# Regrouped loads, a feed-forward's middle units in PSUM and a new instruction order in a two-layer transformer kernel

### What is the reference?

```python
def reference(x, ctx_1024, g_xattn, g_ffn, ...):
    # x, ctx_1024: 32 x 128 x 256, f32
    x = x + tanh(g_xattn[0]) * attention(layernorm(x), ctx, ctx)      # 8 heads of 32, softmax
    x = x + tanh(g_ffn[0]) * relu_ffn(layernorm(x))
    x = x + tanh(g_xattn[1]) * gated_attention(layernorm(x), ctx)     # 16 heads of 64
    x = x + tanh(g_ffn[1]) * moe(layernorm(x))
    return x

def relu_ffn(x):                                  # Win 256x64, W1, b1, W2 64x16, Wout 64x256
    s = x @ Win + bin_
    h = relu(s[..., None] * W1 + b1)              # 16 middle units for each of 64 channels
    g = (h * W2).sum(-1) + b2
    return g @ Wout + bout

def gated_attention(x, ctx):
    q = (layernorm(x) * gamma + beta) @ w_q
    k, v = split(ctx @ w_kv)
    return (softmax(q k^T / 8) v @ w_out + b_out) * tanh(gate)

def moe(h):                                       # 32 experts, top 8 of 4 groups, and 2 shared ones
    combine = grouped top-8 weights of sigmoid(h @ gate_w.T), times 2.5
    routed = sum over e of combine[e] * ((silu(h @ w_gate[e].T) * (h @ w_up[e].T)) @ w_down[e].T)
    return routed + shared expert of the same form
```

### What does the change do?

- The first loads are grouped anew. Constants, `x` and the transposed context of the first pair come in one transfer (`block0`, 1,160 floats for each partition), those of the second pair in another (`block1`, 1,024 floats). The key and the value weights come in two halves each, the context in one transfer. In the arrays that these read, the rows of a partition lie together, mostly 4 KB long.
- The feed-forward's middle units `h` lie in two PSUM banks, used in turn, where they lay in SBUF with a place for each of the eight. From the third on, `hidden` waits for the `second_sums` that read its bank. The first product and the last one move to banks 2 and 3.
- The first attention's update is written back into the bank that it came from, and the residual reads it there. The next transposed probabilities of that bank wait for the residual (`added`) instead of the update (`ov_copied`).
- The lists of all five engines are put in another order. The diff shows the loads in full, and of VectorE's and TensorE's lists the part up to the second attention; ScalarE's and GpSimd's are reordered in the same stages, and the experts' part by a few places.

```diff
@@ -73,43 +73,42 @@
         self.nc, self.a = nc, a
         self.two_banks = [ps(f"banks{i}", [P, 2 * BANK]) for i in range(4)]
         self.bank = [self.two_banks[i // 2][:, i % 2 * BANK:i % 2 * BANK + BANK] for i in range(8)]
-        self.first = sb("constants_a_and_x", [P, PACK_A_WIDTH + NB * D])
-        self.pack_a = self.first[:, 0:PACK_A_WIDTH]
-        self.xs = self.first[:, PACK_A_WIDTH:].rearrange("p (b d) -> p b d", b=NB)
+        self.blocks = [sb("block0", [P, PACK_A_WIDTH + 4 * D]), sb("block1", [P, 4 * D])]
+        self.pack_a = self.blocks[0][:, 0:PACK_A_WIDTH]
         self.pack_b = sb("constants_b", [P, sum(PACK_B.values())])
         self.tg = sb("gates_tanh", [P, 6])
         self.minus_half, self.eps = sb("minus_half", [P, NB]), sb("eps", [P, NB])
-        self.ctxT, self.cv = sb("ctxT", [P, NP, K2, 2, P]), sb("ctx", [P, NB, D])
+        self.cv = sb("ctx", [P, NB, D])
 
         self.xn, self.xb = sb("x_normed", [P, NB, D]), sb("x_plus_bias", [P, NB, D])
...
 
-    def load_first(self, sp):
-
-        sp.dma_start(self.first[:, 0:PACK_A_WIDTH + 2 * D], self.a["first"]).then_inc(self.a_loaded, 16)
-
-    def load_x(self, sp):
-        sp.dma_start(self.xs[:, 2:4, :], self.a["x"][2:4].rearrange("b p d -> p b d")).then_inc(self.x_loaded, 16)
-
-    def load_ctxT(self, sp, p):
-        sp.dma_start(self.ctxT[:, p], self.a["ctxT"][p]).then_inc(self.ctxT_loaded[p], 16)
-
-    def load_context(self, sp, p):
-        sp.dma_start(self.cv[:, 2 * p:2 * p + 2, :], self.a["ctx"][p].rearrange("p (b d) -> p b d", b=2))\
-          .then_inc(self.cv_loaded[p], 16)
+    def load_block(self, sp, p):
+
+        sp.dma_start(self.blocks[p][:], self.a[f"block{p}"][0]).then_inc(self.block_loaded[p], 16)
+
+    def load_context(self, sp):
+        sp.dma_start(self.cv[:], self.a["ctx"][0].rearrange("p (b d) -> p b d", b=NB)).then_inc(self.cv_loaded, 16)
 
     def load_more_constants(self, sp):
...
@@ -210,28 +209,27 @@
         self.raw = sb("attn_w_raw", [P, 2, self.CHUNK])
 
     def load(self, sp, c):
-        if c >= 2:
-
-            self.await_split(sp, c - 2)
+
+        self.await_split(sp, c - 2)
         if c == 2:
 
             sp.wait_ge(self.projection_ready, QUARTERS)
-        sp.dma_start(self.raw[:, c % 2, :], self.k.a["attn_w"][c]).then_inc(self.loaded[c % 2], 16)
-
-    def load_keys(self, sp, q):
-        at = self.quarter(q)
-        sp.dma_start(self.raw[:, 0, at], self.k.a["attn_w"][self.KEY][:, at]).then_inc(self.key_loaded[q], 16)
+        sp.dma_start(self.raw[:, c % 2, :], self.k.a["attn_w"][c - 2]).then_inc(self.loaded[c % 2], 16)
+
+    def load_half(self, sp, c, i):
...
@@ -447,7 +445,7 @@
             pe.wait_ge(s["q_copied"], NB)
         elif n == 0:
 
-            pe.wait_ge(s["ov_copied"], b)
+            pe.wait_ge(s["added"], b)
         else:
             pe.wait_ge(s["pt_copied"][n], b)
         for j in range(4):
...
@@ -503,7 +501,7 @@
         dve.wait_ge(k.tanh_done, 1)
         dve.wait_ge(s["inverse_done"], b + 1)
         dve.wait_ge(s["w_ready"], b + 1)
-        dve.scalar_tensor_tensor(self.upd[:, b, :].rearrange("p (h e) -> p h e", h=H0),
+        dve.scalar_tensor_tensor(self.BW.rearrange("p (h e) -> p h e", h=H0),
                                  self.BW.rearrange("p (h e) -> p h e", h=H0), k.tg[:, TG_X0:TG_X0 + 1],
                                  self.rinv[:, b, :].unsqueeze(2).broadcast_to([P, H0, DH0]),
                                  ALU.mult, ALU.mult).then_inc(s["ov_copied"], 1)
@@ -520,17 +518,17 @@
     def residual(self, dve, b):
         s = self.sem
         dve.wait_ge(s["ov_copied"], b + 1)
-        xb = self.k.xs[:, b, :]
-        dve.tensor_tensor(xb, xb, self.upd[:, b, :], ALU.add).then_inc(s["added"], 1)
+        xb = self.k.x(b)
+        dve.tensor_tensor(xb, self.BW, xb, ALU.add).then_inc(s["added"], 1)
 
 
     def mask_keys(self, act, p):
 
         act.wait_ge(self.k.a_loaded, 16)
-        act.wait_ge(self.k.ctxT_loaded[p], 16)
+        act.wait_ge(self.k.block_loaded[p], 16)
         for j in range(2):
             ins = act.activation(self.keys[:, 2 * p:2 * p + 2, :, j, :],
...
@@ -574,16 +572,17 @@
         self.sem["g_step"] = [sem(f"f0_g_step{p}") for p in range(NP)]
 
 
-        self.BX, self.BS, self.BOUT = ([k.bank[3], k.bank[i]] for i in range(3))
-
-
-        self.h = [proj.qT[:, 0], k.pr[:].rearrange("p i h t -> p (i h t)").rearrange("p (j t) -> p j t", t=2 * P)]
+        self.BX, self.BS, self.BOUT = (k.bank[3], k.bank[3]), (k.bank[2], k.bank[3]), (k.bank[2], k.bank[3])
+
+
+        self.h = [k.bank[i][:, 0:2 * P] for i in range(2)]
 
     def allocate_early(self, sb):
 
         self.xT = [self.a0.qT[:, 2 * p:2 * p + 2].rearrange("p b k t -> p (b k t)")
                    .rearrange("p (k t) -> p k t", k=K2) for p in range(NP)]
-        self.g = [self.a0.upd[:, 2 * p, :] for p in range(NP)]
+        self.g_all = sb("f0_g", [P, NP, 2 * P])
+        self.g = [self.g_all[:, p, :] for p in range(NP)]
         self.b1 = sb("f0_b1", [P, self.HALF])
 
 
@@ -591,6 +590,8 @@
         k, s = self.k, self.sem
         pe.wait_ge(self.norm.xn_ready, 2 * p + 2)
         pe.wait_ge(self.a0.sem["exp_done"], NB * K2)
+        if p == 1:
+            pe.wait_ge(s["xt_copied"], 1)
         for kk in range(K2):
             for j in range(2):
                 at = kk * 2 * P + j * P
@@ -629,13 +630,17 @@
         act.wait_ge(k.b_loaded, 16)
         act.wait_ge(s["b1_ready"], 2)
         act.wait_ge(s["s_ready"], p + 1)
-        act.activation(self.h[p][:, j, :], self.BS[p][:, 0:2 * P], ACT.Relu, bias=self.b1[:, j:j + 1],
+        if j >= 2:
+            act.wait_ge(s["g_step"][p], j - 1)
+        elif p == 1:
+            act.wait_ge(s["g_step"][0], self.HALF - 1 + j)
+        act.activation(self.h[j % 2], self.BS[p][:, 0:2 * P], ACT.Relu, bias=self.b1[:, j:j + 1],
                        scale=k.cb("w1c")[:, j:j + 1]).then_inc(s["h_ready"], 1)
 
 
     def second_sums(self, dve, p, j):
 
-        k, s, h, g = self.k, self.sem, self.h[p][:, j, :], self.g[p]
+        k, s, h, g = self.k, self.sem, self.h[j % 2], self.g[p]
         w2 = k.cb("w2c")
         dve.wait_ge(k.b_loaded, 16)
...
@@ -1207,24 +1212,20 @@
 
         @block.sync
         def _(sp):
-            k.load_first(sp)
-            k.load_ctxT(sp, 0)
-            k.load_x(sp)
-            w.load_keys(sp, 0)
-            w.load_keys(sp, 1)
-            k.load_ctxT(sp, 1)
-            w.load_keys(sp, 2)
-            k.load_context(sp, 0)
-            w.load(sp, 1)
-            w.load_keys(sp, 3)
-            k.load_context(sp, 1)
+            k.load_block(sp, 0)
+            k.load_block(sp, 1)
+            w.load_half(sp, 0, 0)
+            k.load_context(sp)
+            w.load_half(sp, 1, 0)
             k.load_more_constants(sp)
+            w.load_half(sp, 1, 1)
+            w.load_half(sp, 0, 1)
+            w.load(sp, 3)
             w.load(sp, 2)
-            w.load(sp, 3)
+            ex.load(sp, 0)
             ex.load(sp, 1)
-            ex.load(sp, 0)
+            ex.load(sp, 2)
             ex.load(sp, 3)
-            ex.load(sp, 2)
             for e in range(STEADY, NE):
                 ex.load(sp, e)
             ex.store(sp)
...
             a0.output(dve, 1)
             a0.residual(dve, 1)
             a0.inverse_sums(dve, 2)
+            a0.maxima(dve, 3, 0)
+            a0.copy_probs(dve, False, 2, 0)
+            a0.maxima(dve, 3, 1)
             norm1.moments(dve, 1)
-            a0.maxima(dve, 3, 1)
-            a0.copy_probs(dve, False, 2, 0)
-            proj.copy(dve, False, 5)
             norm1.apply(dve, 0)
             norm1.apply(dve, 1)
-            a0.inverse_sums(dve, 3)
             a0.output(dve, 2)
             a0.residual(dve, 2)
             a0.copy_probs(dve, False, 3, 0)
+            proj.copy(dve, False, 5)
             norm1.moments(dve, 2)
-            proj.copy(dve, False, 7)
             ffn.second_sums(dve, 0, 0)
             ffn.second_sums(dve, 0, 1)
+            ffn.second_sums(dve, 0, 2)
+            a0.inverse_sums(dve, 3)
+            ffn.second_sums(dve, 0, 3)
+            proj.copy(dve, False, 7)
             a0.output(dve, 3)
-            ffn.second_sums(dve, 0, 2)
             a0.residual(dve, 3)
-            ffn.second_sums(dve, 0, 3)
+            norm1.moments(dve, 3)
+            ffn.second_sums(dve, 0, 4)
             proj.copy(dve, False, 9)
-            ffn.second_sums(dve, 0, 4)
-            norm1.moments(dve, 3)
             ffn.second_sums(dve, 0, 5)
             ffn.second_sums(dve, 0, 6)
             ffn.second_sums(dve, 0, 7)
             norm1.apply(dve, 2)
             norm1.apply(dve, 3)
-            proj.copy(dve, False, 11)
             ffn.residual(dve, 0)
             ffn.residual(dve, 1)
             norm2.moments(dve, 0)
             norm2.moments(dve, 1)
-            proj.copy(dve, False, 13)
+            proj.copy(dve, False, 11)
             norm2.apply(dve, 0)
             norm2.apply(dve, 1)
```

(98 more changed lines are left out.)

179 lines of the change are left out of this document (86 added, 93 removed).

### What does the profiler show before the change?

How to read it: one execution, slowest core, us unless ns; L and a number is a source line. 1 busy time by engine, 2 the same in 40 slices (tenths; PEclk the granted TensorE clock), 3 DMA queues, 4 the chain that set the end, 5 groups by cost and what they waited for, 6 DMA issues and landing times.

```text
span 259.0 us, 4783 instructions; the slowest of 8 cores (257.8 to 259.5 us)
## 1 busy us (share of the span) xinstructions
PE 239.7 (93%) x1680; PEld 207.5 (80%) x1680; DVE 190.4 (74%) x391; ACT 146.0 (56%) x386; POOL 119.5 (46%) x112
## 2 busy tenths in 40 slices
PE   0699999787799999999999999999999999999993
PEld 0487769467798888899798888888888888888892
DVE  2644969887588989839998668686766768676676
ACT  5379978292899998525337354453535445353420
POOL 2379876423503051952479843525344353535200
PEclk9999999999999999999999999999999999999999
DMA  7960360000033010420023443242323233230002
GB/s 152 278 244 4 96 230 3 0 0 3 5 120 121 3 61 5 121 63 0 3 72 111 124 123 91 91 114 71 121 67 119 75 107 110 75 121 3 0 0 81
DMA packets 7638, 20.64 MB, mean 80 GB/s; under 512 B 832, under 2 KB 1600, under 8 KB 7232
## 3 DMA queue, kind: packets, MB, share of 16 engines
q1 hardware_dynamic: 7616, 20.36, 25.5%
HBM read 19.83 MB, written 0.52 MB: 79 GB/s over the span
## 4 chain that ended last, share of the span: by engine, by line
PE 76%; DVE 11%; ACT 6%; issue 3%; DMA 2%; DVEq 0%; POOL 0%; SPq 0%; ACTq 0%
PE banks L64 19%; PE banks L66 19%; PE banks L65 19%; PE banks L311 3%; PE banks L737 3%; PE banks L718 3%; PE banks L706 3%; DMA constants_a_and_x<-in_x 2%; PE banks L438 2%; DVE x_normed L184 2%; ACT qT L632 1%; DVE constants_a_and_x L1123 1%; PE banks L454 1%; DVE a_update L646 1%; ACT probs L632 1%
## 5 line engine op out<-in xcount | busy, mean ns | idle before, releaser
L1089 POOL TENSOR_TENSOR w_low<-w_raw,w_high 128x768 fp32r<-128x768 f32 x34 | 62.9, 1851 | 61.3 <-ACT w_high L1069 61.3
L1083 ACT ACTIVATE gu_high<-gu 128x512 fp32r<-128x512 f32 x34 | 21.5, 632 | 68.1 <-PE banks L66 62.3
L1123 DVE SCALAR_TENSOR_TENSOR constants_a_and_x<-banks,combine,constants_a_and_x 128x256 f32<-128x256 f32 x136 | 56.3, 477 | 0.0
L66 PE MATMUL banks<-hT_low,w_high 128*128 128x512 f32 (+1 forms) x144 | 54.9, 381 | 0.0
L64 PE MATMUL banks<-hT_high,w_high 128*128 128x512 f32 (+1 forms) x144 | 54.6, 379 | 0.1
L65 PE MATMUL banks<-hT_high,w_low 128*128 128x512 f32 (+1 forms) x144 | 54.6, 379 | 0.0
L1099 DVE TENSOR_TENSOR gu<-silu,banks 128x512 f32<-128x512 f32 x34 | 23.4, 688 | 34.3 <-ACT silu L1076 34.2
L64 PE MATMUL banks<-w_high,gu_high 128*128 128x256 f32 x136 | 38.1, 280 | 0.3 <-DVE gu_low L1108 0.3
L65 PE MATMUL banks<-w_high,gu_low 128*128 128x256 f32 x136 | 37.8, 278 | 0.0
L66 PE MATMUL banks<-w_low,gu_high 128*128 128x256 f32 x136 | 37.7, 278 | 0.0
L66 PEld LDWEIGHTS banks<-hT_low,w_high 128*128 128x128 f32 x144 | 27.1, 188 | 4.8
(11 more groups left out here) (153 smaller groups left out, 466.8 us busy)
## 6 DMA issues: line engine op xcount, KB each, us to landing
w_raw<-in_experts SPq DMA_DIRECT2D x34, 384.0 KB, 3.0
attn_w_raw<-in_attn_w SPq DMA_DIRECT2D x3, 1024.0 KB, 8.9
attn_w_raw<-in_attn_w SPq DMA_DIRECT2D x4, 256.0 KB, 9.0
constants_b<-in_pack_b SPq DMA_DIRECT2D x1, 607.0 KB, 10.8
ctxT<-in_ctxT SPq DMA_DIRECT2D x2, 256.0 KB, 6.2
ctx<-in_ctx SPq DMA_DIRECT2D x2, 256.0 KB, 9.0
out_x<-constants_a_and_x SPq DMA_DIRECT2D x4, 128.0 KB, 1.9
constants_a_and_x<-in_first SPq DMA_DIRECT2D x1, 324.0 KB, 3.0
```

The costliest lines, as they stand in the source:

```text
L66: return pe.matmul(out, ah, bl, start=False, stop=last)
L1083: act.activation(self.gh[:, e % 2], self.gu[:, e % 2], ACT.Copy).then_inc(s["hi_done"], 1)
L1089: pool.tensor_tensor(self.wl[:, r, :], self.raw[:, e % RAW, :], self.wh[:, r, :].bitcast(F32), ALU.subtract)\
L1123: dve.scalar_tensor_tensor(xb, self.BY[e % 2][b // 2][:, b % 2 * D:b % 2 * D + D], self.router.comb[:, b, e:e + 1], xb, ALU.mult, ALU.add)\
```

### How fast was the old version?

| what | value |
|---|---|
| time, median of 3 runs | 261.9 us (261.35 to 262.07) |
| time of the profiled execution | 261.74 us |
| spans of its 8 cores | 257.8 to 259.5 us |
| granted TensorE clock, mean | 0.998 to 1.000 on every core |
| TensorE (PE) busy | 239.7 us, 93% of the span |
| VectorE (DVE) busy | 190.4 us, 74% |
| ScalarE (ACT) busy | 146.0 us, 56% |
| GpSimd (POOL) busy | 119.5 us, 46% |
| chain that ended last | PE 76%, DVE 11%, ACT 6%, issue 3%, DMA 2% |

### Did it help?

Run time went up by 0.79%.

The changed kernel takes 263.49 us (median of 8 runs; 261.91 us before). The ratio is 1.0079, with a 95% interval of 1.006 to 1.0097, so it is 0.8% slower: 1.6 us by the medians, some 2 us by the ratio. One of the eight runs fell in a disturbed state and is left out of the ratio.

What follows compares the result with a forecast made beforehand. TensorE was taken to bound most of the span, but not 45 to 65 us, where VectorE's feed-forward sums lie on the path. The terms gave 261.9 - 2.5 - 0.5 + 0.3 = 259.2 us, range 256.3 to 262.5.

Steps and rivals of the forecast that it cites:

- Sums that read their middle units from PSUM take 476 ns: Feed-forward, VectorE: 14 sums averaging 750 and 624 ns (9.7 us together) fall to 476 ns each, 6.7 us.
- Of the 3.0 us saved on these sums, 2.5 reach the end: Feed-forward, 45 to 65 us: 2.5 of 3.0 us saved reach the end, since TensorE idles 4.3 us there.
- With two banks ScalarE runs at most two steps ahead: Feed-forward middle units: two PSUM banks limit ScalarE to two steps ahead, which should hide behind VectorE's sums.
- The larger first transfer costs 0.3 us: Start: first transfer grows from 324 to about 594 KB, nearly fitting the same time at 142 GB/s; 0.3 us charged.
- The new order gives 0.5 us: Engine lists: first attention's steps move ahead of projection units in TensorE's list; estimated gain 0.5 us, VectorE's work not shortened.
- The strongest way to the other side: First block lands 1.9 us later and bank exchange plus new order stall ScalarE and VectorE: about 263.3 us; slower, chance 0.20.
- the residual's saving: First attention: residual's saving and the update holding its PSUM bank through one more VectorE operation, priced together at nothing.

### Why was the prediction wrong?

The kernel became 0.8% slower (1.0079, interval 1.006 to 1.0097; 263.5 us against 261.9), where 259.2 us was forecast. The main cause is the start. The change brings the first pair's data in one transfer of 580 KB and the second pair's in one of 512 KB, its lists need both before the first scores, and its first steps stand in another order. The first projection unit of TensorE starts at 12.25 us instead of 10.61 in the mean of the cores. With these transfers cut as before and the first steps in the old order, the unit started at 10.46 us and the ratio fell from 1.0079 to 1.0027, which is 1.36 us. How much of it is the transfers and how much the order of the first steps was not run apart. The second cause is GpSimd's new order, which lays two additions over two normalisations of VectorE on the way to the second attention; with GpSimd made to wait there, the ratio fell from 1.0079 to 1.0047, 0.83 us. If the two add up, which was not run, they are the whole 0.8%. And the gain that should have stood against such losses was overrated: the shorter sums of the feed-forward, forecast to bring 2.5 us, brought 1.0 us where they were the only change. Here is the prediction step by step.

- *Sums that read their middle units from PSUM take 476 ns.* Right. They take 482 ns, and VectorE's 14 sums fell from 9.7 to 6.7 us. But PSUM is not faster by itself: of the 112 sums of all cores before the change, the 40 with no GpSimd operation over them took 481 ns too, and the 56 with one over more than half of their time 895 ns in the mean. After it, the 88 of that second kind took 481 ns.
- *Of the 3.0 us saved on these sums, 2.5 reach the end, as TensorE has 4.3 us of idle time there.* This step failed. With the units in PSUM as the only change the kernel took 260.58 us, ratio 0.9961, a gain of 1.0 us. Idle time of TensorE in a stretch is not idle time that the sums make. The list of its waits in the kernel before puts 0.9 us to the sums, 2.5 and 1.0 us to normalised blocks, and 1.4 us to the low part of the normalised input. That 0.9 us is what the gain came to in that order of the lists. With the short sums TensorE's own list was the limit: the projection units that stand ahead of the last product ended when it started (59.4 and 59.3 us on the slowest core).
- *With two banks ScalarE runs at most two steps ahead, which hides behind the sums.* Right as far as the runs go: on the changed kernel's slowest core VectorE waited 0.2 us for these steps. With the units put back in SBUF, with a place for each, the changed kernel took 267.6 us, 3.6 us more by the ratios.
- *The larger first transfer costs 0.3 us, because the queue moved 710 KB in the first 5 us.* This step failed: the start cost 1.36 us. What a queue has moved in all is not what one transfer has landed: 580 KB landed between 4.4 and 7.0 us, depending on the core, and the slowest core makes the time. (The growth is from 324 to 580 KB, 256 KB; the 594 and 270 KB of the prediction mix two units, which changes little.) But the size of the first transfer was not the whole of it either. Cut in two, it let TensorE's first transpose start at 6.24 us again, and the time stayed at 263.6 us. VectorE then waited 3.04 us for the second pair's transfer, as the moments of a block in it stand ahead of the first queries in its list. Merged alone, in the kernel before, the first transfer cost 0.25%. And from TensorE's first transpose to its first projection unit the changed kernel takes 4.2 us on every core, where the old order of the first steps, with the merged transfer, took 3.4 to 3.6. The prediction charged nothing for the second pair's transfer or for this order.
- *The new order gives 0.5 us.* This failed. The kernel gained 0.7 us between the second attention's scores and the router and lost 1.1 us between the feed-forward's last product and those scores. The two normalisations there took 1.52 us with GpSimd's additions over them and 0.73 us when GpSimd waited, and the way to the scores fell from 6.10 to 5.41 us. The Trainium skill's page "SBUF — State Buffer", section "Who interferes with whom", says that VectorE and GpSimd share a pair of SBUF ports, that a VectorE instruction in a two-port mode or with two SBUF inputs contends with GpSimd, and that one with at most one SBUF input outside such a mode does not. The trace agrees on the sums, which with one input in PSUM take 482 ns in the old order of GpSimd's list and in the new one. On the normalisations, which have one input, it shows the clash (1.52 us with GpSimd, 0.73 without) and not the mode they run in. So the change took the clash away from the sums, and its new order laid another one over the normalisations.
- *The strongest way to the other side: the first block 1.9 us later and stalls of the two-bank exchange, 263.3 us.* The time came close to this, and its first half is what happened in kind: the first block landed 1.7 us later in the mean of the cores (5.8 against 4.1 us). Its second half did not happen; GpSimd's additions cost about as much in its place, so the nearness of the number is luck in part.

What stays open: with both causes mended the kernel should stand at about 1.0079 - 0.0052 - 0.0032 = 0.9995, an estimate, and the units alone stand at 0.9961. The 0.9 us between the two were not settled. Nor was the update in PSUM run by itself, which the prediction put at nothing together with the residual's saving. With GpSimd made to wait, 0.4 us of the 1.1 us between the last product and the scores is left without a cause.

### What carries over to other kernels?

Price a faster step by the waits that the trace puts to that step, not by the idle time of the engine behind it: in the kernel before 0.9 us was there to win, and 1.0 came. Add the waits for what stands behind that step in the same engine's list. In the changed kernel, the sums made slower again by units in SBUF were waited for 1.2 us, and the time rose by 3.6 us, as TensorE's waits for two other VectorE steps, among and behind the sums in its list, grew by 2.6 us. This was seen in two pairs of runs of one kernel. Before transfers are merged, follow what the first consumers need, and in which order the lists ask for it; a merged block lands as a whole, and a step that stands early in a list only because its data used to come early will hold all behind it. When GpSimd's list is reordered, look at which VectorE operation on SBUF each of its steps will lie over.

### What did the runs show of the hardware?

- One and the same transfer of 580 KB landed at 4.4 to 5.1 us on cores 1, 2, 5 and 6 and at 6.5 to 7.0 us on cores 0, 3, 4 and 7 of one execution of the changed kernel; the cores' ends lie 3.6 us apart (257.3 to 260.9 us), where they lay 1.7 us apart before.
- With the regrouped transfers the queue did move more for a while: core 3 took 313 and 305 GB/s in the two stretches of 2 us from 8 to 12 us, and 194 and 303 before. It did not help, as the data wanted first came later.
- A single idle stretch of TensorE can have a second price: in the changed kernel with the whole old start (old transfers and old first steps), core 3 waited 2.15 us, was busy 2.85 of 5 us, and its granted clock then was 0.66 in the mean of the next 5 us, a mix of 1.2 and 2.4 GHz. It did not always follow: core 2 of the same execution waited 2.3 us and kept 1.00.
- ScalarE's first table load took 1.28 us in both kernels. With the tanh first in its list it started at 0.72 us on every core, under the transfer; with the masked keys first, as in the change, only at 4.5 to 7.0 us, when the first transfer had landed. Both operations wait for that transfer, so the wait alone does not explain it, and the cause stays open. On core 3 the masked keys were still ready at 9.4 us, ahead of the first queries at 10.1 us, so it cost nothing there.
